# The first feed-forward on blocks of tokens ordered by expert, with two changes to the joint attention

## The edit

The feed-forward of the first layer no longer runs every expert on every token. After the logits, small VectorE operations and four small matmuls give each token a slot in a list ordered by expert, padded so that each expert begins at a multiple of 256 slots (15 blocks of 256 slots always hold all). GpSimd scatters the normalised tokens to these slots in device memory with 16 indirect DMAs. Each block is loaded, transposed and taken through one expert, whose weights ScalarE and GpSimd read at an address held in a register; the block's output is stored, and at the end 16 indirect DMAs gather the outputs back to the tokens' places. The slots are filled with zeros during the output projection of the joint attention. The output bias of the expert is added by small matmuls during the scatter. In the joint attention, the two pairs of maxima on context keys stand third and sixth of ten in place of last, and the product with the last, 26-row tile of values runs over all 128 rows, the rows behind the 26th being zero in the values. `RouteTop1` is removed; the packed weights lose the masks' selectors and gain three small constant tables.

```diff
-L0F_CUT = 16 + 5 * (C * P + D)
+BLOCK = 256
+NB0 = (NTOK + 8 * (BLOCK - 1)) // BLOCK
+L0F_CUT = 16 + 2 * P + 8 + NB0 + D
...
+def one_expert(net, xT, xn, x, w, const, scale, slots_x, slots_y, cleared, fetch):
+    E, NB, H = 8, NB0, BLOCK // P
+    NX, NW, NH, NY = 3, 3, 3, 3
+    XB, GATE, Y = (0, 1, 6), 2, 4
...
+        @block.sync
+        def _(sp):
+            def load(i):
+                if i >= NX:
+                    sp.wait_ge(turned, i - NX + 1)
+                sp.dma_start(xs[:, i % NX], rows(slots_x, i)).then_inc(x_in[i % NX], 16)
+            for pack in fetch:
+                pack.fetch(sp)
+            for g in range(G):
+                sp.wait_ge(scattered[g], 16 * GT)
+            for i in range(NX):
+                load(i)
+            for i in range(NB):
+                if i + NX < NB:
+                    load(i + NX)
+                sp.wait_ge(y_taken, i + 1)
+                sp.dma_start(rows(slots_y, i), yb[:, i % NY].rearrange("p (h d) -> p h d", h=H))\
+                    .then_inc(stored[i % NY], 16)
+        @block.tensor
+        def _(pe):
+            def turn(i):
+                pe.wait_ge(x_in[i % NX], 16 * (i // NX + 1))
+                if i >= len(XB):
+                    pe.wait_ge(x_split, i - len(XB) + 1)
+                for c in range(C):
+                    for k in range(H):
+                        ins = pe.transpose(net.ps[:, XB[i % len(XB)], c * BLOCK + k * P:c * BLOCK + (k + 1) * P],
+                                           xs[:, i % NX, k, c * P:(c + 1) * P], net.ident[:])
+                ins.then_inc(turned, 1)
+            def up(i):
+                pe.wait_ge(x_split, i + 1)
+                pe.wait_ge(w_split, i + 1)
+                if i >= 2:
+                    pe.wait_ge(act_done, i - 1)
+                for u in range(2):
+                    for c in range(C):
+                        ins = products(pe, net.ps[:, GATE + i % 2, u * BLOCK:(u + 1) * BLOCK],
+                                       lambda a: w_parts[a][:, i % NW, 512 * u + c * P:512 * u + (c + 1) * P],
+                                       lambda a: x_parts[a][:, i % NX, c * BLOCK:(c + 1) * BLOCK],
+                                       u == 0 and c == 0, c == C - 1)
+                ins.then_inc(up_done, 1)
+            def down_mm(i):
+                pe.wait_ge(hidden_ready, i + 1)
+                if i >= 2:
+                    pe.wait_ge(y_taken, i - 1)
+                for k in range(H):
+                    for u in range(2):
+                        ins = products(pe, net.ps[:, Y + i % 2, k * D:(k + 1) * D],
+                                       lambda a: h_parts[a][:, i % NH, u * BLOCK + k * P:u * BLOCK + (k + 1) * P],
+                                       lambda a: w_parts[a][:, i % NW, 512 * u + 256:512 * u + 512],
+                                       k == 0 and u == 0, u == 1)
+                ins.then_inc(down_done, 1)
...
+            every = chosen[:].rearrange("p t e -> p (t e)")
+            pe.matmul(net.ps[:, 3, 0:1], every, ones[:], start=True, stop=True).then_inc(counted, 1)
+            pe.matmul(net.ps[:, 2, 0:P], tri[:], every, start=True, stop=False, skip_group_check=True)
...
+            pe.matmul(net.ps[:, 3, 0:E], counts[:], same[:], start=True, stop=True)
+            pe.matmul(net.ps[:, 2, 0:P], counts[:], tri_t[:], start=False, stop=True, skip_group_check=True)\
+                .then_inc(placed, 1)
...
+            pe.wait_ge(init_taken, 2 * G)
+            for i in range(3):
+                turn(i)
+            up(0)
+            for i in range(NB):
+                if i + 1 < NB:
+                    up(i + 1)
+                if i + 3 < NB:
+                    turn(i + 3)
+                down_mm(i)
+        @block.scalar
+        def _(act):
+            experts = {}
+            def weights_upper(i):
+                experts[i] = act.value_load(expert[0:1, i:i + 1], min_val=0, max_val=E - 1)
+                if i >= NW:
+                    act.wait_ge(down_done, i - NW + 1)
+                act.copy(w_parts[0][:, i % NW, :].bitcast(F32R),
+                         unit[:, bass.ds(experts[i], 1), :].rearrange("p o n -> p (o n)")).then_inc(w_upper, 1)
+            def take_x(i):
+                act.wait_ge(turned, i + 1)
+                if i >= NX:
+                    act.wait_ge(up_done, i - NX + 1)
+                act.copy(x_parts[0][:, i % NX, :].bitcast(F32R), net.ps[:, XB[i % len(XB)], :]).then_inc(x_upper, 1)
...
+            act.wait_ge(expert_ready, 1)
+            act.wait_ge(w.landed, 16)
+            for i in range(2):
+                weights_upper(i)
+            for i in range(2):
+                take_x(i)
+            for i in range(NB):
+                act.wait_ge(up_done, i + 1)
+                if i >= 2:
+                    act.wait_ge(hidden_ready, i - 1)
+                for u in range(2):
+                    at = slice(u * BLOCK, (u + 1) * BLOCK)
+                    ins = act.activation(h[:, i % 2, at], net.ps[:, GATE + i % 2, at], ACT.Gelu,
+                                         bias=b1[:, bass.ds(experts[i], 1), u])
+                ins.then_inc(act_done, 1)
+                if i + 2 < NB:
+                    take_x(i + 2)
+                    weights_upper(i + 2)
+            net.rows.root_table(act)
+        @block.gpsimd
+        def _(pool):
+            pool.memset(pick[:], 0.0).then_inc(pick_cleared, 1)
+            pool.wait_ge(cleared, 16)
+            pool.wait_ge(slots_ready, 1)
+            for n, t in enumerate(order):
+                pool.indirect_dma_start(slots_x, bass.IndirectOffsetOnAxis(slots[:, n:n + 1], 0), xn[:, t, :], None)\
+                    .then_inc(scattered[n // GT], 16)
+            pool.wait_ge(expert_ready, 1)
+            for i in range(NB):
+                e = pool.value_load(expert[0:1, i:i + 1], min_val=0, max_val=E - 1)
+                pool.wait_ge(w_upper, i + 1)
+                for u in range(2):
+                    at = slice(512 * u, 512 * (u + 1))
+                    ins = rest(pool, w_parts[1][:, i % NW, at],
+                               unit[:, bass.ds(e, 1), at].rearrange("p o n -> p (o n)"), w_parts[0][:, i % NW, at])
+                ins.then_inc(w_split, 1)
+            for k in range(NY):
+                pool.wait_ge(stored[k], 16 * len(range(k, NB, NY)))
+            for n in sorted(range(T), key=lambda n: order[n]):
+                t = order[n]
+                pool.indirect_dma_start(yg[:, t, :], None, slots_y, bass.IndirectOffsetOnAxis(slots[:, n:n + 1], 0))\
+                    .then_inc(gathered[t // GT], 16)
+        @block.vector
+        def _(v):
...
+            def rest_x(i):
+                v.wait_ge(x_upper, i + 1)
+                rest(v, x_parts[1][:, i % NX, :], net.ps[:, XB[i % len(XB)], :], x_parts[0][:, i % NX, :])\
+                    .then_inc(x_split, 1)
+            def hidden(i):
+                v.wait_ge(act_done, i + 1)
+                if i >= NH:
+                    v.wait_ge(down_done, i - NH + 1)
+                do(upper(v, h_parts[0][:, i % NH, :], h[:, i % 2, :]))
+                rest(v, h_parts[1][:, i % NH, :], h[:, i % 2, :], h_parts[0][:, i % NH, :]).then_inc(hidden_ready, 1)
+            def take_y(i):
+                v.wait_ge(down_done, i + 1)
+                if i >= NY:
+                    v.wait_ge(stored[i % NY], 16 * (i // NY))
+                v.tensor_copy(yb[:, i % NY, :], net.ps[:, Y + i % 2, :]).then_inc(y_taken, 1)
...
+            v.tensor_copy(slots[:], slot[:]).then_inc(slots_ready, 1)
...
+            for i in range(2):
+                rest_x(i)
+            for i in range(NB):
+                hidden(i)
+                if i + 2 < NB:
+                    rest_x(i + 2)
+                if i > 0:
+                    take_y(i - 1)
+            take_y(NB - 1)
+            v.wait_ge(init_taken, 2 * G)
+            for g in range(G):
+                v.wait_ge(gathered[g], 16 * GT)
+                for t in range(g * GT, (g + 1) * GT, 2):
+                    xk, yk = (ap[:, t:t + 2, :].rearrange("p t d -> p (t d)") for ap in (x, yg))
+                    step(v.scalar_tensor_tensor(xk, yk, scale, xk, ALU.mult, ALU.add))
+                step.settle()
+                net.rows.take(v, step, x, range(g * GT, (g + 1) * GT))
...
-                pool.memset(vt[:], 1.0).then_inc(ones_in, 1)
+                pool.memset(vt[:, :, 0:NK - 1], 1.0)
+                pool.memset(vt[:, :, NK - 1], 0.0).then_inc(tail_cleared, 1)
+                pool.wait_ge(tail_cleared, 1)
+                pool.memset(vt[0:KT[NK - 1], :, NK - 1, :, HD:HD + 1], 1.0).then_inc(ones_in, 1)
...
-            pairs = [("self", j, k) for j in range(4) for k in range(2)] + [("ctx", i, 0) for i in range(2)]
+            own = [("self", j, k) for j in range(4) for k in range(2)]
+            pairs = own[0:2] + [("ctx", 0, 0)] + own[2:4] + [("ctx", 1, 0)] + own[4:8]
...
```

(182 more changed lines are left out.)

1 line of the change is left out of this document (removed).

## The program it belongs to

```python
logits = xf @ Wg + bg                       # xf: 2048 x 256, Wg: 256 x 8
gates = jax.nn.softmax(logits, axis=-1)
idx = jnp.argmax(gates, axis=-1)
h = jax.nn.gelu(jnp.einsum('th,ehi->tei', xf, W1) + b1, approximate=False)   # i = 256
y = jnp.einsum('tei,eih->teh', h, W2) + b2
out = jnp.take_along_axis(y, idx[:, None, None], axis=1)[:, 0, :]
...
x = x + jnp.tanh(g_xattn[0]) * _L0_xattn_ref(_layernorm(x, axis=-1), ctx_1024, ...)
x = x + jnp.tanh(g_ffn[0]) * _L0_ffn_ref(_layernorm(x, axis=-1), ...)
```

## Baseline

| | |
|---|---|
| median of 3 runs (lowest to highest) | 2615.2 us (2609.23 to 2626.3) |
| the profiled execution's own time, its span | 2633.71 us, 2631.8 us |
| TensorE busy (MATMUL) | 2220.1 us, 84% |
| VectorE, ScalarE, GpSimd busy | 1842.8, 1383.8, 1091.7 us |
| granted TensorE clock, mean of the span | 0.906 |

### Its profile

One profiled execution on the slowest core, in us unless ns is written; L12 is line 12 of the kernel. 1 busy time (PEld: TensorE's weight loads), 2 busy tenths in 40 slices (PEclk: granted clock), 3 DMA queues, 4 the chain that ended last, 5 costly groups with the idle time before them and its releaser, 6 DMA issues. The chain is left out here.

```text
span 2631.8 us, 43047 instructions
## 1 busy us (share of the span) xinstructions
PE 2220.1 (84%) x15536; PEld 1605.9 (61%) x15536; DVE 1842.8 (70%) x3902; ACT 1383.8 (53%) x3188; POOL 1091.7 (41%) x1125
## 2 busy tenths in 40 slices
PE   6899999979997999869999778887998887895255
PEld 6344334358886666548888566766776766674123
DVE  6888888656766555477776567586657576657896
ACT  4488888744445544343333235555435655433697
POOL 1233232115544443235555266363535363432554
PEclk9799999879998999889999898989898989997587
DMA  4244344130000000020000200001000001001000
GB/s 104 31 52 52 43 53 49 22 140 1 1 1 1 1 1 1 1 124 1 1 1 1 82 1 1 2 1 78 14 1 1 2 1 37 1 1 56 0 0 33
DMA packets 14177, 65.32 MB, mean 25 GB/s; under 512 B 5008, under 2 KB 5520, under 8 KB 12176
## 3 DMA queue, kind: packets, MB, share of 16 engines
q0 software_dynamic: 8064, 18.19, 6.0%
q1 hardware_dynamic: 5904, 44.38, 4.8%
HBM read 39.42 MB, written 2.10 MB: 16 GB/s over the span
## 5 line engine op out<-in xcount | busy, mean ns | idle before, releaser
L2766 ACT ACTIVATE probs<-psum 128x512 f32<-128x512 f32 (+1 forms) x640 | 344.5, 601 | 115.6 <-PE psum L2703 99.5
L2805 DVE TENSOR_REDUCE max_parts<-psum 128x1 f32<-128x512 f32 x512 | 314.5, 674 | 50.6 <-PE psum L2651 50.5
L196 PE MATMUL psum<-x_upper,weights_upper 128*128 128x512 f32 (+2 forms) x624 | 252.1, 404 | 27.1 <-POOL weights_rest L208 14.3
L196 PE MATMUL psum<-x_rest,weights_upper 128*128 128x512 f32 (+2 forms) x624 | 249.3, 400 | 0.0
L196 PE MATMUL psum<-x_upper,weights_rest 128*128 128x512 f32 (+2 forms) x624 | 247.6, 397 | 0.0
L2703 PE MATMUL psum<-q_stack,k_stack 50*128 50x512 f32 (+1 forms) x640 | 246.3, 471 | 0.3 <-ACT probs L2766 0.3
L196 PE MATMUL psum<-weights_upper,hidden_upper 128*128 128x256 f32 (+2 forms) x768 | 243.6, 317 | 2.8 <-DVE x_tok L400 2.5
L208 POOL TENSOR_TENSOR weights_rest<-L1f,weights_upper 128x256 fp32r<-128x256 f32 x216 | 178.6, 854 | 148.3 <-ACT weights_upper L338 148.3
L196 PE MATMUL psum<-weights_upper,hidden_rest 128*128 128x256 f32 (+2 forms) x768 | 218.5, 285 | 0.0
L196 PE MATMUL psum<-weights_rest,hidden_upper 128*128 128x256 f32 (+2 forms) x768 | 218.2, 284 | 0.0
L2713 PE MATMUL psum<-probs,v_tok 128*17 128x256 f32 (+1 forms) x2560 | 208.2, 409 | 0.0
(11 more groups left out here) (472 smaller groups left out, 6172.7 us busy)
## 6 DMA issues: line engine op xcount, KB each, us to landing
k_stack<-k_parts POOLq DMA_DIRECT2D x56, 147.2 KB, 3.8
L1f<-in_L1f SPq DMA_DIRECT2D x1, 6016.0 KB, 20.7
L2f<-in_L2f SPq DMA_DIRECT2D x2, 2268.0 KB, 9.9
L1x<-in_L1x SPq DMA_DIRECT2D x1, 4226.0 KB, 14.5
k_stack<-k_parts POOLq DMA_DIRECT2D x56, 73.6 KB, 4.1
L2a<-in_L2a SPq DMA_DIRECT2D x2, 2048.0 KB, 12.3
q_stack<-q_parts POOLq DMA_DIRECT2D x56, 64.0 KB, 3.5
L0f<-in_L0f SPq DMA_DIRECT2D x1, 3456.0 KB, 14.8
```

The lines of the kernel that those rows point to most:

```text
L196: ins = pe.matmul(out, lhsT(a).bitcast(F32R), rhs(b).bitcast(F32R), start=start and n == 0, stop=stop and n == len(PASSES) - 1, skip_group ...
L2766: act.activation(pb[0:m, n % NPB, (1 - e) * 512:(2 - e) * 512], net.ps[0:m, ST + (2 * n + e) % NS, :], ACT.Exp, scale=HD ** -0.5)\
L2805: ins = v.tensor_reduce(mx3[:, u % 2, a + 4 * e, k:k + 1], src, AX.X, ALU.max)
```

## Measured

The kernel now needs 2.7% less time.

The changed kernel took 2547.84 us (median of four runs, 2544.47 to 2554.94) against 2615.01 us (2609.23 to 2626.3) for the kernel before: a ratio of 0.9731, 95% interval 0.9705 to 0.9757. The forecast was 2548 us. The total was met. Three of the terms behind it were off by 8 to 18 us, with errors that cancel, and the gain in the joint attention had another cause than the one the forecast put first.

The account below looks back on a forecast made before the run. TensorE was taken to bound the old first feed-forward; replacing its 203 us with 145 us saves 58 us and the joint changes 10 us: 2615 - 58 - 10 = 2547 us, likeliest 2548 us, range 2512 to 2592 us.

Parts of the forecast that it names:

- the one the forecast put first: Joint attention: TensorE's 7.1 us of waits for ScalarE at the short context maxima should mostly go once spread out.
- TensorE bounds the old feed-forward, and what comes is serial ends plus blocks: First feed-forward: TensorE busy 200.47 of 203 us; new stretch 145 us with serial ends, 58 us saved.
- A block takes 5 us and its loads and stores are hidden: Feed-forward blocks: 5 us each, 75 us for 15; loads and stores hidden, as DMA was idle there.
- GpSimd is the nearest limit, 3.3 us a block: Feed-forward blocks: GpSimd's four weight quarters, 0.84 us each, take about 3.3 us if larger operations save nothing.
- Ends of 40 us ahead and 30 us behind: Around the blocks: VectorE steps 6, scatters 20, landing, load and first block 14 us ahead; last store, gathers, sums behind.
- The joint changes give 10 us, since the waits for ScalarE mostly go: Joint attention: both changes together save 10 us, as waits mostly go and some low-clock spells behind them.
- the way in which the forecast could fail: Scatters and gathers: each indirect DMA holds GpSimd some 3.5 us, the 32 cost 74 us more, giving 2622 us.
- the part named second: Joint attention: some spells of low clock behind the waits for ScalarE should go too, within the 10 us.

Follow-up runs that it names:

- the blocks alone: Changed kernel with the order of the maxima, the value product and the fill of the values put back as before the change: 2557.1 us, ratio 0.9767.

## Review

### Why the total was right and some of its steps were wrong

The main cause of the outcome is that the first feed-forward computes one expert for a token and not eight: the blocks alone took 2557.1 us against 2618.2 us, 61 of the 67 us. TensorE had been busy 200.5 of 203 us there, and 64 steps of 18 products and a mask product gave way to 15 blocks of 24 products.

**TensorE bounds the old feed-forward, and what comes is serial ends plus blocks: right.** The forecast set 145 us against 203 us, 58 us saved. The traces have 154.3 us from the ready choice of the experts to the next layer norm (549.6 to 703.9 us) against 212.4 us (578.4 to 790.8 us), 58.1 us saved. Both sides were taken 9 us too short: the forecast had left out some microseconds behind the choice and the last sums of the old kernel, and mis-sized parts of the new one.

**A block takes 5 us and its loads and stores are hidden: wrong, and this was the largest miss.** From the first up product (581.3 us) to the last output copied (673.9 us) the 15 blocks took 92.6 us, 6.2 us each, against 75 us. The forecast reasoned that DMA was idle in the stretch. Bandwidth was not the question (the DMA engines were busy 0.24 of the stretch); the order was. The sync queue issues the load of a block behind the store of an earlier one, which waits for that output, and the transposes that wait for the load stand ahead of the down products that make the next output. With the load issued one step earlier and nothing else changed, TensorE's waits for blocks in the loop fell from 28.0 to 1.6 us, the 15 blocks took 59.5 us (4.0 us each) in place of 92.6, and the kernel fell from 2547.8 to 2518.0 us. So the work of a block fits into less than the 5 us of the forecast; what it left out was the wait. The Trainium skill, page "DMA: Bandwidth & Descriptors", section "Rules for kernel authors", asks to issue a DMA early, compute, and wait for it late. The 30 us are what that was worth here.

**GpSimd is the nearest limit, 3.3 us a block: wrong in size.** It needed 2.14 us a block, as its two 512-column operations cost 1.07 us each and not twice the 0.84 us of a 256-column one in the old stage. It sat idle 60.8 us waiting for ScalarE in the blocks.

**Ends of 40 us ahead and 30 us behind: the first 8 us too long, the second right.** Ahead it was 31.7 us (549.6 to 581.3): the short VectorE steps took 3.6 and not 6 us, and landing, load and the start of the first block 7 and not 14 us. Behind it was 30.0 us (673.9 to 703.9). The indirect DMAs, for which the profile before had no price, start 1.28 us (scatter) and 1.32 us (gather) apart in the mean against an estimate of 1.2 us. The 32 of them hold some 41 us of the path, so their price was rightly named as the way in which the forecast could fail.

**The joint changes give 10 us, since the waits for ScalarE mostly go: right in size, wrong in cause.** The whole change took 9 us less than the blocks alone (2547.8 against 2557.1 us, ratios 0.9731 and 0.9767, whose intervals overlap), and both joint changes with the old feed-forward took 13 us less than the kernel before (2605.4 against 2618.5 us, ratio 0.9943, 0.9919 to 0.9968). But the waits went from 7.1 to 7.7 us. What went is the part named second, the low clock, though not behind the waits: in the heads of the kernel before it fell to 0.50, the lower of the two levels (1.2 GHz), for 3.4 us near every third head, and with the changes it stayed at 1.0 (2.4 GHz) from 97 to 500 us. Nine such spells at half clock are an estimate of 15 us, near the 9 to 13 us by which the medians fell. Three single edits to the kernel before each removed these spells from the steady heads: the context maxima spread out (ratio 0.9968), moved but still together (0.9956), and the last value product over 128 rows in place of 26 (0.9947). What they share is that 26-row products and short context maxima no longer follow each other. That these two neighbours set off the spells fits all three there, but it is not the whole condition. The same neighbours stand in every head, and only about every third has a spell. And with the maxima moved together, one spell of 7 us stands in the last head behind 26-row products alone. No run put other light work in that place, so it stays open whether the kind of the products or their timing counts. The Trainium skill, page "TensorE: Matmul & The Clock Gate", section "A second HAM failure mode: psum-queue depth-cycling", tells of small idle times between groups of products that make the clock swing. Here the largest wait in the place is 0.3 us, and the same 7 to 8 us of waits remain where the clock stays up, so by themselves they did not set it.

So the blocks were taken 18 us too short, the end ahead 8 us too long, the old stretch 9 us too short, and the total came out within 1 us. That closeness is luck in part; the structure of the sum was sound, the loop from one block to the next was not looked through.

### What to carry to other kernels

Work that is cut per block leaves a loop whose period is set by its longest closed chain. Follow that chain through every queue, the DMA-issuing one too: an in-order queue that puts a load behind a store ties the next input to the last output, even with buffers free and bandwidth idle. A change that sorts rows before computing pays for two serial ends; price them as carefully as the work saved. And where a busy TensorE shows a clock below 1.0 in a window, look at what stands just ahead of the low spell: reordering equal work can bring the time back, and two such remedies may share one gain.

### What the runs showed of the hardware that was not expected

- A product over 26 rows is no cheaper than one over 128: eight of them with 256 columns take 0.62 us against 0.63 us, and the next product starts 0.55 us behind their start against 0.56 us. Padding with zeros cost TensorE nothing.
- The start of full clock in the heads varies between executions of equal code: the window from 97 to 110 us was at 1.00 in one execution and at 0.50 in another, and the heads then ended at 506.4 and 515.7 us. A pair of single profiles can mislead by 10 us here; the two first ones suggested 26 us for the joint changes, where the medians have 9 to 13 us.
- Indirect DMAs of 128 rows of 1 KB, issued from GpSimd, start 1.28 us apart as scatters. As gathers they start mostly 1.26 us apart, and 1.32 us in the mean. In both, 0.30 us of it is issue.
- ScalarE's copy of 1,024 columns from an address held in a register took 1.05 us. What loading the register costs is not counted in the profile, and no run took it apart.
